# Transposes of stripes and of nine x passes by DMA from f16 halves in SBUF, and four PSUM banks in turn for the gate and up products

**Trace summary.** The page is one execution under the profiler, slowest core; times in us unless marked ns, Lnnn a source line. Parts: engine busy times, 40 slices in busy tenths (PEclk is TensorE's granted clock), DMA queues, the critical chain, the costliest instruction groups (busy, mean ns, idle before and its releaser), DMA issues.

```text
span 942.9 us, 11505 instructions
## 1 busy us (share of the span) xinstructions
PE 895.1 (95%) x4260; PEld 441.4 (47%) x4260; DVE 552.3 (59%) x877; ACT 491.2 (52%) x638; POOL 355.2 (38%) x219
## 2 busy tenths in 40 slices
PE   7999999979998999689997999898999999999996
PEld 4556444435444444334554555444544444444442
DVE  1477778887776798477554876577841311131145
ACT  4678778736974778357633445498840122022110
POOL 0555445644544746245572200368740111022000
PEclk9999999989999999989998999999999999999998
DMA  9941700010000110101010000010000001000111
GB/s 350 417 198 50 280 0 32 31 34 31 1 31 0 62 61 32 62 0 32 1 32 1 1 1 1 1 31 1 1 0 1 1 1 45 1 1 0 45 46 46
DMA packets 9992, 46.24 MB, mean 49 GB/s; under 512 B 1488, under 2 KB 2256, under 8 KB 7120
## 3 DMA queue, kind: packets, MB, share of 16 engines
q1 hardware_dynamic: 9360, 44.46, 12.3%
q10 hardware_dynamic: 576, 1.05, 0.3%
HBM read 41.31 MB, written 4.19 MB: 48 GB/s over the span
## 4 chain that ended last, share of the span: by engine, by line
PE 71%; DVE 11%; issue 5%; DVEq 4%; POOL 4%; ACT 3%; DMA 2%; SPq 0%; ACTq 0%; POOLq 0%
PE bank L979 16%; PE bank L970 15%; PE bank L1097 12%; PE bank L1044 8%; PE bank L856 5%; DVEq L1302 3%; PE bank L908 3%; PE bank L931 3%; PE bank L868 2%; PE bank L889 2%; DVE big L1301 2%; PE bank L935 1%; PE bank L900 1%; DMA big<-gate_T_in 1%; DVE sring L1285 1%
## 5 line engine op out<-in xcount | busy, mean ns | idle before, releaser
L970 PE MATMUL bank<-x_reg,big 128*128 128x512 f16 x1040 | 243.0, 380 | 0.0
L979 PE MATMUL bank<-x_reg,big 128*128 128x512 f16 x1040 | 242.1, 379 | 0.0
L1285 DVE SCALAR_TENSOR_TENSOR sring<-bank,u_sc,sring 128x512 f32<-128x512 f32 x108 | 80.2, 743 | 152.1 <-PE bank L979 137.1
L491 POOL TENSOR_TENSOR attn<-sring,attn 128x512 f16<-128x512 f32 x64 | 96.8, 1513 | 175.8 <-ACT attn L678 175.1
L970 PEld LDWEIGHTS bank<-x_reg,big 128*128 128x128 fp8e4 (+1 forms) x1040 | 102.2, 98 | 123.3 <-issue 6.1
L979 PEld LDWEIGHTS bank<-x_reg,big 128*128 128x128 fp8e4 (+1 forms) x1040 | 101.8, 98 | 116.4
L670 ACT ACTIVATE sring<-bank,g_sc 128x512 f32<-128x512 f32 x108 | 73.6, 682 | 149.3 <-PE bank L970 148.9
L1044 PE MATMUL bank<-big,attn 128*128 128x512 fp8e4 x512 | 125.8, 391 | 18.9 <-DVE attn L1378 18.9
L554 POOL TENSOR_TENSOR attn<-sring,attn 128x512 f16<-128x512 f32 x24 | 32.6, 1358 | 153.0 <-ACT attn L694 153.0
L1044 PEld LDWEIGHTS bank<-big,attn 128*128 128x128 f16 x512 | 50.8, 100 | 77.3 <-DVE attn L1378 20.4
L1301 DVE TENSOR_TENSOR big<-big,attn 128x1408 f32<-128x1408 f32 x42 | 77.5, 1846 | 0.3
(11 more groups left out here) (146 smaller groups left out, 1085.4 us busy)
## 6 DMA issues: line engine op xcount, KB each, us to landing
big<-w_in SPq DMA_DIRECT2D x24, 704.0 KB, 4.1
big<-gate_T_in SPq DMA_DIRECT2D x4, 1024.0 KB, 12.5
big<-up_T_in SPq DMA_DIRECT2D x4, 1024.0 KB, 22.2
x_nat<-x_nat_in SPq DMA_DIRECT2D x4, 1024.0 KB, 22.7
big<-down_T_in SPq DMA_DIRECT2D x4, 1024.0 KB, 20.0
x_reg<-x_T_in SPq DMA_DIRECT2D x3, 1024.0 KB, 19.8
out<-x_nat SPq DMA_DIRECT2D x3, 1024.0 KB, 3.9
x_reg<-x_T_in ACTq DMA_DIRECT2D x4, 256.0 KB, 5.9
```

The lines of the kernel that those rows point to most:

```text
L491: pool.tensor_tensor(lring[:, n % 4, :], sring[:, n % 2, :], hring[:, n % 4, :], ALU.subtract).then_inc(ff[0].lo, 1)
L970: m = pe.matmul(gate_ps(n)[:, :], w, x, start=(i == 0), stop=(i == len(ops[0]) - 1))
L979: m = pe.matmul(up_ps(n)[:, :], w, x, start=(i == 0), stop=(i == len(ops[1]) - 1))
L1285: STT(out=sring[:, n % 2, :], in0=up_ps(n)[:, :], scalar=sc, in1=sring[:, n % 2, :], op0=ALU.mult, op1=ALU.mult).then_inc(f.h, 1)
```

**Old kernel.**

| what | value |
|---|---|
| median of 3 runs | 945.67 us (944.52 to 946.47) |
| profiled execution, its time and its span | 944.7 us, 942.9 us |
| mean granted TensorE clock | 0.983 |
| TensorE matmul busy | 895.1 us, 95%, 4,260 matmuls |
| VectorE, ScalarE, GpSimd busy | 552.3, 491.2, 355.2 us (59%, 52%, 38%) |
| chain that ended last | TensorE 71%, VectorE 11%, issue 5%, VectorE's sequencer 4%, GpSimd 4% |
| DMA of the whole run | 46.24 MB, mean 49 GB/s |

**Reference program.**

```python
x = ln(x + attn(x, Wqkv0, bqkv0, Wo0, bo0))
# ternary: wq = sign(w) * (|w| > 0.7 * mean|w|), times a scale per row
x = ln(x + bit(silu(bit(x, gate)) * bit(x, up), down))
x = ln(x + attn(x, Wqkv1, bqkv1, Wo1, bo1))
# NF4: per block of 64, w / absmax is put to the nearest of 16 codes, times absmax
x = ln(x + (silu(x @ nf4(w1).T) * (x @ nf4(w2).T)) @ nf4(w3).T)
```

**Change tried.** In nine batch passes (x of the batches for which X_AT gives a tile) ScalarE and VectorE make both halves of an x tile in natural order in SBUF, and two DMA transposes put them where the products read them. All 12 stripes are handled alike. The three x batches that are transposed inside attention stay on TensorE. Bank X[3] is free, so gate and up products take four banks in turn. The queue of SyncE is ordered by tile number; the maximum rows and scale rows use a tile's up bank ahead of its product; the hidden ring has three slots for four; the four Y banks are read one after the other into one area and added to x later; the loads for the w3 maxima and the maxima themselves are moved to other tiles; the first q and k products of layer 0 alternate by k tile.

```diff
-CUM1 = [NQ * STRIPES0 + min(NQ * STRIPES1, max(0, NQ * STRIPES1 * (n - 3) // 14)) for n in range(N1)]
+CUM1 = [NQ * STRIPES0 + min(NQ * STRIPES1, max(0, NQ * STRIPES1 * (n - 3) // 13)) for n in range(N1)]
-X_AT = [(0, 3, 1), (0, 9, 2), (0, 20, 3), (0, 27, 4), (0, 43, 5), (0, 59, 6), (1, 3, 9), (1, 7, 10), (1, 13, 11)]
+X_AT = [(0, 3, 1), (0, 9, 2), (0, 20, 3), (0, 27, 4), (0, 43, 5), (0, 58, 6), (1, 3, 9), (1, 8, 10), (1, 23, 11)]
+X_NUM = {i: k for k, (_, _, i) in enumerate(X_AT)}
+X_TILES = {(phase, n + t): (TT * k + t, i, t) for k, (phase, n, i) in enumerate(X_AT) for t in range(TT)}
+W_AT = {(0, n + 3) if (phase, s < NSTR) == (0, True) else (1, 2) if phase == 0 else (1, n + 2): s
+        for s, (phase, n) in enumerate(DONE_AT)}
+ROWS_AT = 14
+MAXROW_AT = (20, 27)
-MAX3_AT = {38: 0, 40: 1, 44: 2, 48: 3}
+MAX3_AT = {38: 0, 42: 1, 46: 2, 50: 3}
+AM3_AT = (35, 39, 43, 47)
...
         def gate_ps(n):
-            return X[(2 * n) % 3]
+            return X[(2 * n) % 4]
         def up_ps(n):
-            return X[(2 * n + 1) % 3]
+            return X[(2 * n + 1) % 4]
...
+            def transpose_x(e, b, t):
+                for half, dst in zip(x_st(e), (xh[b], xl[b])):
+                    sp.dma_start(dst[:, :, t * P:(t + 1) * P], half, transpose=True).then_inc(s_xt[e % 2], 16)
+            def transpose_stripe(s):
+                if s < NSTR:
+                    for half, dst in zip(w_st[0], (w12h, w12l)):
+                        sp.dma_start(dst[:, s * NT1:(s + 1) * NT1, :], half, transpose=True).then_inc(s_wt, 16)
+                else:
+                    c = s - NSTR
+                    _, r, b0 = w3_part[c]
+                    at0 = r * F1 - BLK * b0
+                    for half, dst in zip(w_st[1], (w3h, w3l)):
+                        sp.dma_start(dst[:, :, c * P:(c + 1) * P], half[:, at0:at0 + STRIPE], transpose=True).then_inc(s_wt, 16)
...
+            for n in range(2, N0):
+                next_stripe(0, n)
+                transposes(0, n)
+                if n == 18:
+                    sp.wait_ge(v_am, NSTR)
+                    sp.dma_start(wraw1, io["wqkv1"]).then_inc(s_wraw1, 16)
+                if n in AM3_AT:
+                    load_am3(AM3_AT.index(n))
+            wait_xt(sp, X_NUM[6])
...
+            for n in range(2, 3 * NT1 - 3):
+                next_stripe(1, n)
+                transposes(1, n)
...
+            def upper(phase, n):
+                if (phase, n) in X_TILES:
+                    e, i, t = X_TILES[phase, n]
+                    act.wait_ge(ln, 4 * (i + 1))
+                    wait(act, s_xt[e % 2], 32 * (e // 2))
+                    act.activation(x_st(e)[0], x_tile(i % B, t), ACT.Copy, scale=XSCALE).then_inc(x_hi_st, 1)
+                if (phase, n) in W_AT:
+                    s = W_AT[phase, n]
+                    if s == NSTR:
+                        act.wait_ge(at[1].v_mm, B)
+                    act.wait_ge(nf.dq, s + 1)
+                    wait(act, s_wt, 32 * s)
+                    act.activation(w_st[phase][0][:, 0:STRIPE], nacc[s % 2], ACT.Copy).then_inc(w_hi_st, 1)
...
+            act.wait_ge(s_wt, 32 * NSTR)
             q_evac(1, 0)
...
                 else:
-                    pe.wait_ge(f.h, n - 1)
+                    pe.wait_ge(f.silu, n - 1)
                 for i, (w, x) in enumerate(ops[0]):
                     m = pe.matmul(gate_ps(n)[:, :], w, x, start=(i == 0), stop=(i == len(ops[0]) - 1))
                 m.then_inc(f.g_mm, 1)
+                if n < 2:
+                    pe.wait_ge(a.exp, 4 * (B - 1) + 2 * n + 2)
+                else:
+                    pe.wait_ge(f.h, n - 1)
                 if between is not None:
-                    between()
-                if n == 0:
-                    pe.wait_ge(a.exp, 4 * (B - 1) + 2)
-                else:
-                    pe.wait_ge(f.silu, n)
+                    between(up_ps(n))
...
+            def max_row(k, ps):
+                pe.wait_ge(v_mdiag, k + 2)
+                pe.matmul(ps[:, 0:P], ones[:, :], mdiag[k + 1], start=True, stop=True).then_inc(t_max, 1)
+                pe.wait_ge(v_max, k + 1)
...
+            def lower(phase, n):
+                if (phase, n) in X_TILES:
+                    e, i, t = X_TILES[phase, n]
+                    dve.wait_ge(x_hi_st, e + 1)
+                    hi, lo = x_st(e)
+                    STT(out=lo, in0=x_tile(i % B, t), scalar=XSCALE, in1=hi, op0=ALU.mult, op1=ALU.subtract).then_inc(x_lo_st, 1)
+                if (phase, n) in W_AT:
+                    s = W_AT[phase, n]
+                    dve.wait_ge(w_hi_st, s + 1)
+                    hi, lo = (half[:, 0:STRIPE] for half in w_st[phase])
+                    TTo(lo, nacc[s % 2], hi, ALU.subtract).then_inc(w_lo_st, 1)
...
-            def add_y(b):
+            def scale_y(b):
                 dve.wait_ge(ff[0].d_mm, NT0 * (b + 1))
                 for t in range(TT):
-                    TTo(xs[b], Y[t][:, :], sc_bc[:, :], ALU.mult).then_inc(ff[0].y_rd, 1)
-                    dve.drain()
-                    TTo(x_tile(b, t), x_tile(b, t), xs[b], ALU.add)
-                    dve.drain()
+                    TTo(xs[b][:, t * H:(t + 1) * H], Y[t][:, :], sc_bc[:, :], ALU.mult).then_inc(ff[0].y_rd, 1)
+                dve.drain()
+            def add_x(b, tiles):
+                for t in tiles:
+                    TTo(x_tile(b, t), x_tile(b, t), xs[b][:, t * H:(t + 1) * H], ALU.add)
+                dve.drain()
```

More of the change, by code:

```diff
@@ L101 @@
 DONE_AT = [tile_of(NQ * s + NQ - 1) for s in range(12)]
-GROUPS = ((0, 4), (4, 4), (8, NT1 - 8))
-W3_AT = {2: 0} | {DONE_AT[NSTR + c][1] + 3: c for c in (1, 2, 3)}
-ROWS_AT = 2
-X_AT = [(0, 3, 1), (0, 9, 2), (0, 20, 3), (0, 27, 4), (0, 43, 5), (0, 59, 6), (1, 3, 9), (1, 7, 10), (1, 13, 11)]
[L109 to L117, removed]
-MAX3_AT = {38: 0, 40: 1, 44: 2, 48: 3}
+X_AT = [(0, 3, 1), (0, 9, 2), (0, 20, 3), (0, 27, 4), (0, 43, 5), (0, 58, 6), (1, 3, 9), (1, 8, 10), (1, 23, 11)]
[5 more added lines that the diff above has]
+MAXROW_AT = (20, 27)
+MAX_AT = {3: 1, 5: 2, 7: 3, 8: 7, 10: 4, 11: 5, 13: 6}
+MAX3_AT = {38: 0, 42: 1, 46: 2, 50: 3}
+AM3_AT = (35, 39, 43, 47)
 RC_COUNT = {s: i + 1 for i, s in enumerate([0] + list(MAX_AT.values()) + [NSTR + c for c in MAX3_AT.values()])}
-def groups_at(phase, n, place):
-    return [(i, g) for i, g in enumerate(T_PLAN) if g[:3] == (phase, n, place)]
 def build(nc, io):
@@ L201, in build, with x_st @@
         t_pool = [view(attn, 1760, 352, U8), view(attn, 6144, 352, U8)]
+        w_st = [[view(attn, 3648, 704, F16), view(attn, 4352, 704, F16)],
+                [view(x_reg, 6144, 720, F16), view(x_reg, 6864, 720, F16)]]
+        def x_st(e):
+            reg, at = (x_reg, 2048) if e >= TT * X_NUM[11] else (w_reg, 1536)
+            at += 512 * (e % 2)
+            return view(reg, at, 256, F16), view(reg, at + 256, 256, F16)
         w3h = view(big, 0, 2816, F16).rearrange("p (k f) -> p k f", k=NT1)
@@ L210, in build @@
         pT = view(attn, 4608, 2048).rearrange("p (t q) -> p t q", t=TT)
-        hring = view(attn, 2560, 1024, F16).rearrange("p (s f) -> p s f", s=4)
-        lring = view(attn, 3584, 1024, F16).rearrange("p (s f) -> p s f", s=4)
-        xs = [view(attn, 4608, 512)] * (B - 1) + [view(big, 0, 512)]
+        hring = [view(attn, at, 256, F16) for at in (2624, 2368, 2112)]
+        lring = [view(attn, 2880 + 256 * i, 256, F16) for i in range(3)]
+        xs = [view(x_reg, 2048 * b, 2048) for b in range(B)]
         wraw1 = view(big, 15872, 1536)
@@ L310, in build @@
         ln_last = sem("ln_last")
-        t_mm = sem("t_mm")
-        t_hi = sem("t_hi")
-        t_lo = sem("t_lo")
+        t_max = sem("t_max")
+        v_max = sem("v_max")
+        r_mm, r_hi, r_lo = sem("r_mm"), sem("r_hi"), sem("r_lo")
+        x_hi_st, x_lo_st = sem("x_hi_st"), sem("x_lo_st")
+        s_xt = [sem("s_xt0"), sem("s_xt1")]
+        w_hi_st, w_lo_st, s_wt = sem("w_hi_st"), sem("w_lo_st"), sem("s_wt")
         class AttnSems:
@@ L369, in x_batch, with wait_xt @@
             return x_nat[:, b * TT * H:(b + 1) * TT * H]
+        def wait_xt(eng, k):
+            for m in range(2):
+                eng.wait_ge(s_xt[m], 16 * TT * (k + 1))
         block = ctx.enter_context(nc.Block())
@@ L434, in _, with transposes, next_stripe @@
             sp.dma_start(amx[0], io["w12n"][7]).then_inc(s_amx[0], 16)
-            sp.wait_ge(at[0].y_rd, B * TT)
-            sp.dma_start(wo, io["wo"][1]).then_inc(s_wo1, 16)
-            sp.dma_start(bo_bc, io["bo"][1]).then_inc(s_bo1, 16)
+            def transpose_x(e, b, t):
[11 more added lines that the diff above has]
+                        sp.dma_start(dst[:, :, c * P:(c + 1) * P], half[:, at0:at0 + STRIPE], transpose=True).then_inc(s_wt, 16)
+            def transposes(phase, n):
+                if (phase, n - 1) in X_TILES:
+                    e, i, t = X_TILES[phase, n - 1]
+                    sp.wait_ge(x_lo_st, e + 1)
+                    transpose_x(e, i % B, t)
```

(155 more changed lines are left out.)

111 lines of the change are left out of this document (25 added, 86 removed).

**Outcome.** Change in run time: -3.4%.

The changed kernel takes 913.59 us (913.17 to 914.11), the kernel before 945.41 us beside it: a ratio of 0.9663, 95% interval 0.9646 to 0.968, or 31.8 us less. The profiled execution has a span of 912.3 us at a mean granted clock of 0.982.

The account below looks back on a forecast made before the run. TensorE was taken to bound the kernel where the change acts. From 945.7 us, 30, 6 (waits inside transpose groups), 17 and 4 came off, 6 and 2 were added: about 897, with the fourth bank 895 us, range 872 to 922.

Parts of the forecast that it names:

- VectorE has room, so what leaves TensorE comes off the time nearly one for one: Feed-forward stages: TensorE's matmuls run without a gap, the other engines have room, so removed TensorE work shortens the kernel nearly fully.
- The 30 us forecast for this term: TensorE's queue: removing 276 transposes, four of which put 0.43 us between two product groups, gives about 30 us.
- The pauses at the end of a batch: Down products waiting for VectorE, 18.9 us in three places: 17 us of it was counted as going.
- The reading of the longest: Longest down-product wait, 11.1 us: VectorE waits 10.57 us for a stripe's load, then does four multiply and add pairs.
- The slow products behind the pauses: Matmuls behind each down-product pause, 3.59 in place of 1.89 us: 4 us less.
- The round trips: TensorE standing still for two maximum rows and the scale rows: about 2 us each, 6 us added together.
- The late hidden tiles and transfers: Little slack for each stage's last stripes before their transposes and for the ring of three hidden tiles: 2 us added.
- The fourth bank: Gate and up products: TensorE may run ahead over a busy VectorE, giving one or two us more.
- Slow DMA transposes: Nine passes: tile halves over 10 us delay ScalarE and TensorE some 8 us each, about 970 us; slower had 0.07.

**Why the prediction's time held and its sum did not.**

The forecast was 895 us in a range of 872 to 922, and the kernel took 913.59 us (945.41 before). The direction and the range held, the range because it was 50 us wide. The expected gain was 50 us and 31.8 came.

**Main cause.** The kernel got 31.8 us faster because 276 transposes left TensorE (30.4 us of its busy time) and because VectorE no longer waits for a load ahead of the down products. It did not get 50 us faster because the dequantization on VectorE, with ScalarE and GpSimd tied to it, could not follow a faster TensorE. TensorE stands still as long as before, 33.6 us for 34.6, only elsewhere. With the same 276 transposes' time put back on TensorE in the changed kernel it took only 10.8 us more. With VectorE's 84 stripe adds (the adds of the NF4 dequantization) at half width in the changed kernel, the other half of each stripe left without its steps, and TensorE's work untouched, it took 890.38 us, 23.2 us less. So most of what was left to gain hung on VectorE's load and on the delays that its adds and GpSimd's operations give each other, which these runs do not separate.

**The step that failed: VectorE has room, so what leaves TensorE comes off the time nearly one for one.** Over the whole span VectorE was 59% busy, which looks like room. The stretches (us; for each engine busy us with instructions; granted clock, DMA share, GB/s) show less of it. First the kernel before: tiles 2 to 32 and 32 to 63 of the first feed-forward, and the tiles of the second in which stripes are dequantized:

```profile
107.00:285.00 178.00, 170.20 (x821) 82.01 (x820) 139.78 (x180) 126.59 (x152) 88.89 (x52) 0.98 0.11 39
285.00:474.00 189.00, 174.87 (x832) 83.19 (x831) 133.87 (x165) 122.83 (x147) 94.96 (x53) 0.96 0.09 31
584.00:690.00 106.00, 99.51 (x499) 49.81 (x498) 75.07 (x92) 81.72 (x99) 62.29 (x31) 1.00 0.03 8
```

Then the changed kernel:

```profile
108.00:282.00 174.00, 161.32 (x725) 71.60 (x724) 143.45 (x171) 127.82 (x147) 101.36 (x52) 0.97 0.29 72
282.00:445.00 163.00, 161.34 (x747) 72.68 (x745) 146.63 (x155) 119.28 (x136) 104.79 (x53) 1.00 0.28 68
550.00:660.00 110.00, 92.97 (x410) 40.87 (x409) 82.50 (x84) 78.78 (x88) 61.15 (x30) 0.92 0.22 46
```

After the time come the busy times of TensorE, its weight loads, VectorE, ScalarE and GpSimd. VectorE was 79%, 71% and 71% busy before and is 82%, 90% and 75% busy after. The 30 us forecast for this term were 10.8 us when they were put back alone. With the stripe adds at half width they cost 18.1 us, and in tiles 32 to 63 their whole 8.3 us.

The share alone does not say where TensorE will stand. Its pauses are 12.7 us in tiles 2 to 32, where VectorE is 82% busy, and 17.0 us in the second feed-forward, but 1.7 us in tiles 32 to 63, where VectorE is 90% busy, and the half-width adds gave 11.0 us, 8.3 us and only 2.2 us there. The long pauses lie where TensorE must have VectorE's answer at once: the maximum rows (4.9 us), the end of the first batch (4.6 us), the scale rows (11.6 us). That VectorE's backlog comes to light at these points is read from the waits. No run took such a point out.

**VectorE got more work in the bargain.** The lower halves are now computed from two operands in SBUF and not from PSUM, and the stripe adds themselves became slower. Two of the three groups of adds before (busy us, mean ns | idle before), then the same after, with the x remainder:

```profile
L1301 DVE TENSOR_TENSOR big<-big,attn 128x1408 f32<-128x1408 f32 x42 | 77.5, 1846 | 0.3
...
L1301 DVE TENSOR_TENSOR big<-big,w_reg 128x1408 f32<-128x1408 f32 x12 | 21.8, 1820 | 0.8 <-ACT w_reg L657 0.7
```

```profile
L1302 DVE TENSOR_TENSOR big<-big,attn 128x1408 f32<-128x1408 f32 x42 | 88.6, 2110 | 0.8
...
L1302 DVE TENSOR_TENSOR big<-big,w_reg 128x1408 f32<-128x1408 f32 x12 | 27.2, 2269 | 3.7 <-ACT w_reg L708 3.5
...
L1272 DVE SCALAR_TENSOR_TENSOR w_reg<-x_nat,w_reg 128x512 f16<-128x512 f32 x32 | 29.4, 920 | 0.0
```

With the third group, which has big on both sides (58.6 and 61.1 us), the adds went from 157.9 to 176.9 us at the same count. The x remainder took 692 ns a tile from PSUM and takes 920 ns from SBUF.

**The pauses at the end of a batch.** 17 of 18.9 us of TensorE's wait for VectorE to read the Y banks were forecast to go, and 14.3 went: one of 4.6 us is left, behind a chain of small scale operations on VectorE. The reading of the longest was right, a load that VectorE waited for: moving only the last maxima from tile 48 to 50 in the kernel before gave 8.3 us. By the traces, reading the Y banks one after the other also took away a pause that the forecast had not counted, at the entry of the second attention, where TensorE stood behind four multiply and add pairs on VectorE. Before, then after:

```profile
499.80 7.38 PE L856 MATMUL bank<-x_reg,w_reg 128*128 128x512 f16 x24 [5.34 <-ACT attn L588]
```

```profile
465.95 5.34 PE L901 MATMUL bank<-x_reg,w_reg 128*128 128x512 f16 x24 [0.83 <-ACT attn L636]
```

The stage is 5.2 us shorter. This gain had no term in the forecast and is luck.

**The slow products behind the pauses** were to give back 4 us. The down products take 2.3 us less (125.8 to 123.5), but the gate and up products take 5.2 us more (485.1 to 490.3): the longest pauses now lie ahead of them.

**The round trips**, in which TensorE makes the maximum rows or scale rows and stands until VectorE or ScalarE has read them, were put at 6 us in all. They are 4.9 and 11.6 us, and the products behind run slower: the 12 matmuls after the scale rows took 5.28 us for 2.75. With the scale rows moved to tile 3, ahead of the stripe steps, the kernel took 913.91 us, no less. There the round trip took 2.7 us, near the 2 us forecast. TensorE stood another 2.9 us because VectorE had not yet made the matrices for the rows, and 5.5 us more of waiting appeared at the gate and up banks of other tiles. So most of the 11.6 us is the lateness of VectorE and ScalarE, the same missed step again, though this run shows only 5.5 us of it as backlog at other tiles.

**The late hidden tiles and transfers** were put at 2 us. TensorE waits 10.3 us for ScalarE, GpSimd and VectorE at hidden tiles, and not at all for the transfers.

**The fourth bank** was put at one or two us. With three banks the changed kernel took 915.12 us, 1.5 us more, with overlapping intervals, so no gain of it is shown.

**Slow DMA transposes,** the way to a slower kernel, did not come: 2.5 us for half an x tile, and 3.7 us (median) from the first issue of a pair to the landing of the second, far from 10.

What the experiments account for: 8.3 us for the maxima's place alone in the kernel before, 10.8 us for TensorE's time in the changed one. The rest of 31.8 us is not split by a run, and as the two were measured in different kernels they need not add up. Put side by side, the kernel before with the late maxima and the changed one with the transposes' time back have like TensorE work. By their traces the latter gains 1.7 and 9.3 us in the two halves of the first feed-forward and 5.1 us at the attention, and loses 7.7 us in the second feed-forward and 1.2 us at the start. In these two profiled executions it is 7.7 us faster, by the medians 11.5 us (935.84 and 924.36).

**What to carry to other kernels.**

Before work is taken off the busiest engine, read in every stage how busy the next one is, how much of its work is bound to the first one's pace, and where the first must have its answer at once. Here an engine that is 59% busy over the span was 71 to 79% busy in the stages that count, and 30 us taken off the first engine were worth 11 us. The share is a warning and no forecast: the stage with the highest one, 90%, had the shortest pauses. When a pause is long, move its instruction to a quiet place and read all the waits again: what comes back elsewhere is backlog, what stays is the price of the round trip, and the new place can bring a wait of its own. Look also at what stands ahead of the longest wait. Here VectorE's work was placed two tiles too early for its load, and putting that right was worth 8.3 us for one number, a quarter of what the whole change gave.

**What the runs showed of the hardware.**

- A DMA transpose within SBUF of 128 x 512 f16 took 2.5 us from issue to landing, and one of 128 x 1408 3.6 to 3.8 us (medians), with two issued back to back on the queue of SyncE. TensorE's gate matmuls took 379 ns in the run with fewest pauses, DMA transposes beside them, and 380 ns in the kernel before.
- VectorE's adds of two SBUF operands and GpSimd's operations lengthen each other. The timeline of the changed kernel has an add that began ahead of GpSimd's operation (603.03) and kept its 1.62 us, and one that began behind GpSimd's (624.00) and took 2.92 us:

```profile
603.03 1.62 DVE L1302 TENSOR_TENSOR big<-big,w_reg 128x1408 f32<-128x1408 f32 x1
...
603.54 2.13 POOL L602 TENSOR_TENSOR attn<-sring,attn 128x512 f16<-128x512 f32 x1 [4.99 <-ACT attn L749]
...
622.58 2.86 POOL L549 TENSOR_TENSOR big<-big,rc 128x1408 f32<-128x1408 f32 x1
...
624.00 2.92 DVE L1302 TENSOR_TENSOR big<-big 128x1408 f32<-128x1408 f32 x1 [0.97 <-ACT big L708]
...
631.07 1.16 POOL L602 TENSOR_TENSOR x_reg<-sring,x_reg 128x512 f16<-128x512 f32 x1 [3.13 <-ACT x_reg L749]
```

  Of the 63 adds of the first feed-forward before the change, the 9 with GpSimd idle beside them took 1.62 us on average and the 12 with GpSimd busy for at least 95% of their time 2.44 us. In the changed kernel 19 of 63 are of the second kind. Whether a DMA transpose beside an add lengthens it too is not settled. Where GpSimd was busy for half to 95% of the add, it took 1.69 us with one under way (12 adds) and without (5). Where GpSimd was busy for 95% or more, it was 2.75 us with one (12) and 2.45 us without (7). And with VectorE's adds at half width, GpSimd's unchanged work took 330.9 us for 375.1. The Trainium skill, page "SBUF — State Buffer", section "SBUF: two separate sides", says that VectorE with two SBUF inputs and GpSimd take turns on one shared pair of ports, the later one blocked until the first is through, and that DMA does not compete with either. On the ports these rows agree: the 128 x 512 operation of GpSimd took 2.13 us behind an add and 1.16 us without one. On the DMA the 1.69 us agree, and the 2.75 and 2.45 us leave it open.
- After a pause of 11.6 us at the second feed-forward, 12 matmuls took 5.28 us for 2.75. The granted clock was 0.50 from 634.60 to 639.40 us, the lower of its two levels (1.2 of 2.4 GHz), and 1.00 from 639.80 us on. With the scale rows at tile 3 the 12 matmuls behind them took the same 5.28 us, at 0.50, though TensorE had stood only 2.87 and 2.74 us, with four small matmuls between. Pauses of 0.2 to 1.3 us in the first feed-forward left the products behind them at 1.90 us for 8, 1.89 without a pause.
